# Two transformer-like layers on eight cores: x is laid down by transposes ahead of the score weights, and two of four value items get their bias on TensorE

## The diff under test

- x is put into PSUM by four transposes of an item (`xr`), with no score weights; the score products (`sc`) follow as products of 77 columns, once the item's statistics have been taken. `xr` of item 0 stands ahead of `sw`, the product that makes the score weights.
- Values of items 2 and 3: PE first multiplies an identity by the bias, spread over 512 columns, adds the projection to it, and ACT copies the result. Items 0 and 1 keep DVE's addition.
- The two tiles that need one head each for 128 queries come first (`TILES`, `EQUAL`); the pair with the mixed tile comes second.
- Turning a tile (`tu`) and multiplying by the values (`pv`) are cut into halves, the mask product (`mk`) is apart from the energies (`e`), the last transposes (`xt`) are apart from the last product (`ff`), and on DVE `op`, `e` and `dn` are cut in two each.
- All order lists are new. Written fills: 28 before, 17 after.

```diff
-WARM_UP = 9
+WARM_UP = 8
...
-TILES = [[(0, P, 0, P)], [(1, P, 0, OWN), (5, 0, OWN, OWN)], [(0, 0, 0, P)], [(1, 0, 0, P)], [(2, 0, 0, P)],
+TILES = [[(0, 0, 0, P)], [(1, 0, 0, P)], [(0, P, 0, P)], [(1, P, 0, OWN), (5, 0, OWN, OWN)], [(2, 0, 0, P)],
          [(3, 0, 0, P)], [(4, 0, 0, OWN), (6, 0, OWN, OWN)], [(7, 0, 0, OWN)]]
 NT = len(TILES)
 ROWS_OF = [sum(n for _, _, _, n in parts) for parts in TILES]
 
 PAIRS = NT // 2
-EQUAL = [OWN, P, P, OWN]
+EQUAL = [P, OWN, P, OWN]
 
 
 O_HEADS = [(0, 1), (2, 3), (4, 7), (6, 5)]
-OUT_PARTS = {1: [(0, 0, OWN, 0, P, 0), (0, OWN, P, 0, OWN, 0)],
-             0: [(1, 0, P, 0, P, 0), (2, 0, P, 0, P, 1), (0, OWN, P, OWN, OWN, 3), (3, 0, P, 0, OWN, 2), (3, 0, OWN, OWN, OWN, 3)]}
+OUT_PARTS = {1: [(1, 0, OWN, 0, P, 0), (1, OWN, P, 0, OWN, 0)],
+             0: [(0, 0, P, 0, P, 0), (2, 0, P, 0, P, 1), (1, OWN, P, OWN, OWN, 3), (3, 0, P, 0, OWN, 2), (3, 0, OWN, OWN, OWN, 3)]}
 SUMS = SEGS * OWN
...
-ORDER_PE = [("fill", 1), ("sw", 0), ("sb", 0), ("sc", 0), ("fill", 1), ("mix", 0), ("sc", 1), ("kv", 0), ("sc", 2),
-            ("pt", 0), ("x1", 0), ("fill", 1), ("fill", 1), ("fill", 1), ("fill", 1), ("fill", 1), ("fill", 1),
-            ("sc", 3), ("pt", 1), ("nt", 0), ("x1", 1), ("vp", 0), ("pt", 2), ("kp", 0), ("x1", 2), ("pt", 3),
-            ("nt", 1), ("x1", 3), ("qp", 0), ("kp", 1), ("nt", 2), ("nt", 3), ("vp", 1), ("kp", 2), ("kp", 3)]
-ORDER_DVE = [("sw", 0), ("sb", 0), ("st0", 0), ("mix", 0), ("as", 0), ("st0", 1), ("pn", 0), ("st0", 2), ("as", 1),
-             ("st1", 0), ("pn", 1), ("no", 0), ("st0", 3), ("as", 2), ("st1", 1), ("pn", 2), ("as", 3), ("pn", 3),
-             ("no", 1), ("st1", 2), ("st1", 3), ("no", 2), ("vo", 0), ("no", 3), ("vo", 1)]
-ORDER_ACT = [("sw", 0), ("ex", 0), ("kv", 0), ("pt", 0), ("ex", 1), ("no", 0), ("pt", 1), ("nt", 0), ("ex", 2),
-             ("pt", 2), ("ex", 3), ("no", 1), ("pt", 3), ("kh", 0), ("nt", 1), ("no", 2), ("qh", 0), ("no", 3),
-             ("nt", 2), ("kh", 1), ("nt", 3), ("kh", 2), ("kh", 3)]
-
-
-ORDER_POOL = [("r0", 0), ("r0", 1), ("r0", 2), ("r1", 0), ("r0", 3), ("ma", 0), ("r1", 1), ("kb", 0), ("r1", 2),
-              ("r1", 3), ("gr", 0), ("wf", 0), ("kb", 1), ("rw", 0), ("rw", 1), ("xo", 0), ("lp", 0), ("rw", 2),
-              ("xo", 1), ("rw", 3), ("lp", 1)]
-LOOP_PE = [("fill", 1), ("sc", 0), ("vp", 2), ("vp", 3), ("tu", 0), ("sc", 1), ("tu", 1), ("rr", 0), ("wf", 1),
-           ("pv", 0), ("tu", 2), ("sc", 2), ("rr", 1), ("tu", 3), ("pv", 1), ("tu", 4), ("op", 0), ("sc", 3),
-           ("tu", 5), ("rr", 2), ("zT", 0), ("pv", 2), ("tu", 6), ("e", 0, 0), ("e", 0, 1), ("tu", 7), ("rr", 3),
-           ("op", 1), ("pv", 3), ("tt", 0, 0), ("oz", 1), ("tt", 0, 1), ("rx", 0, 0), ("tp", 0, 0), ("tp", 0, 1),
-           ("zT", 1), ("rx", 0, 1), ("e", 1, 0), ("e", 1, 1), ("wt", 0, 0), ("fill", 1), ("wt", 0, 1), ("tt", 1, 0),
-           ("ff", 0), ("rx", 1, 0), ("tt", 1, 1), ("tp", 1, 0), ("rx", 1, 1), ("tp", 1, 1), ("wt", 1, 0),
-           ("wt", 1, 1), ("ff", 1), ("fill", 1), ("fill", 1), ("fill", 1), ("fill", 1), ("fill", 1), ("fill", 1),
-           ("fill", 1), ("fill", 1), ("fill", 1)]
-LOOP_DVE = [("mx", 0), ("mx", 1), ("vo", 2), ("tu", 0), ("rc", 0), ("vo", 3), ("mx", 2), ("tu", 1), ("mx", 3),
-            ("rc", 1), ("at", 0), ("tu", 2), ("mx", 4), ("tu", 3), ("mx", 5), ("wf", 0), ("at", 1), ("tu", 4),
-            ("rc", 2), ("op", 0), ("mx", 6), ("tu", 5), ("mx", 7), ("at", 2), ("rc", 3), ("tu", 6), ("e", 0, 0),
-            ("tu", 7), ("e", 0, 1), ("dn", 0, 0), ("at", 3), ("oh", 1), ("dn", 0, 1), ("op", 1), ("n1", 0, 0),
-            ("n1", 0, 1), ("e", 1, 0), ("e", 1, 1), ("uT", 0), ("dn", 1, 0), ("dn", 1, 1), ("n1", 1, 0),
-            ("n1", 1, 1), ("x3", 0), ("uT", 1), ("x3", 1), ("ff", 0), ("ff", 1)]
-LOOP_ACT = [("ex", 0), ("ex", 1), ("tu", 0), ("tu", 1), ("rr", 0), ("ex", 2), ("ex", 3), ("tu", 2), ("rr", 1),
-            ("tu", 3), ("ex", 4), ("ex", 5), ("tu", 4), ("tu", 5), ("rr", 2), ("zT", 0), ("ex", 6), ("ex", 7),
-            ("tu", 6), ("zb", 0), ("tu", 7), ("rr", 3), ("e", 0, 0), ("e", 0, 1), ("tt", 0, 0), ("tt", 0, 1),
-            ("rx", 0, 0), ("zT", 1), ("rx", 0, 1), ("zb", 1), ("e", 1, 0), ("tt", 1, 0), ("e", 1, 1), ("tt", 1, 1),
-            ("rx", 1, 0), ("rx", 1, 1), ("x3", 0), ("x3", 1)]
+ORDER_PE = [("xr", 0), ("sw", 0), ("xr", 1), ("sc", 0), ("sb", 0), ("sc", 1), ("mix", 0), ("xr", 2), ("kv", 0),
+            ("pt", 0), ("fill", 1), ("x1", 0), ("pt", 1), ("sc", 2), ("xr", 3), ("x1", 1), ("nt", 0), ("sc", 3),
+            ("kp", 0), ("vp", 0), ("pt", 2), ("pt", 3), ("nt", 1), ("x1", 2), ("x1", 3), ("qp", 0), ("kp", 1),
+            ("nt", 2), ("vp", 1), ("nt", 3), ("kp", 2), ("kp", 3)]
+ORDER_DVE = [("sw", 0), ("st0", 0), ("st0", 1), ("sb", 0), ("as", 0), ("mix", 0), ("pn", 0), ("as", 1), ("st0", 2),
+             ("pn", 1), ("st1", 0), ("as", 2), ("no", 0), ("st0", 3), ("st1", 1), ("as", 3), ("pn", 2), ("pn", 3),
+             ("no", 1), ("st1", 2), ("st1", 3), ("no", 2), ("no", 3), ("vo", 0), ("vo", 1)]
+ORDER_ACT = [("sw", 0), ("ex", 0), ("pt", 0), ("ex", 1), ("kv", 0), ("pt", 1), ("no", 0), ("nt", 0), ("ex", 2),
+             ("ex", 3), ("no", 1), ("kh", 0), ("pt", 2), ("pt", 3), ("nt", 1), ("qh", 0), ("no", 2), ("kh", 1),
+             ("no", 3), ("nt", 2), ("nt", 3), ("kh", 2), ("kh", 3)]
+
+
+ORDER_POOL = [("r0", 0), ("r0", 1), ("r0", 2), ("r1", 0), ("r0", 3), ("r1", 1), ("r1", 2), ("wf", 0), ("r1", 3),
+              ("gr", 0), ("xo", 0), ("kb", 0), ("rw", 0), ("ma", 0), ("xo", 1), ("kb", 1), ("rw", 1), ("rw", 2),
+              ("rw", 3), ("lp", 0), ("lp", 1)]
+LOOP_PE = [("vp", 2), ("sc", 0), ("fill", 1), ("vp", 3), ("tu", 0, 0), ("tu", 0, 1), ("sc", 1), ("tu", 1, 0),
+           ("rr", 0), ("wf", 1), ("tu", 1, 1), ("pv", 0, 0), ("tu", 2, 0), ("tu", 2, 1), ("pv", 0, 1), ("sc", 2),
+           ("rr", 1), ("tu", 3, 0), ("tu", 3, 1), ("pv", 1, 0), ("pv", 1, 1), ("tu", 4, 0), ("op", 0), ("tu", 4, 1),
+           ("sc", 3), ("tu", 5, 0), ("rr", 2), ("tu", 5, 1), ("zT", 0), ("pv", 2, 0), ("pv", 2, 1), ("mk", 0, 0),
+           ("tu", 6, 0), ("tu", 6, 1), ("e", 0, 0), ("mk", 0, 1), ("tu", 7, 0), ("e", 0, 1), ("tu", 7, 1), ("rr", 3),
+           ("op", 1), ("pv", 3, 0), ("pv", 3, 1), ("tt", 0, 0), ("oz", 1), ("tt", 0, 1), ("rx", 0, 0), ("tp", 0, 0),
+           ("tp", 0, 1), ("zT", 1), ("rx", 0, 1), ("mk", 1, 0), ("e", 1, 0), ("mk", 1, 1), ("fill", 1), ("e", 1, 1),
+           ("fill", 1), ("wt", 0, 0), ("tt", 1, 0), ("wt", 0, 1), ("tt", 1, 1), ("rx", 1, 0), ("tp", 1, 0),
+           ("tp", 1, 1), ("rx", 1, 1), ("wt", 1, 0), ("xt", 0), ("wt", 1, 1), ("xt", 1), ("ff", 0), ("ff", 1),
+           ("fill", 1), ("fill", 1), ("fill", 1), ("fill", 1), ("fill", 1)]
+LOOP_DVE = [("mx", 0), ("mx", 1), ("tu", 0), ("rc", 0), ("mx", 2), ("mx", 3), ("tu", 1), ("tu", 2), ("rc", 1),
+            ("wf", 0), ("at", 0), ("mx", 4), ("tu", 3), ("mx", 5), ("at", 1), ("tu", 4), ("op", 0), ("m2", 0),
+            ("rc", 2), ("cn", 0), ("mx", 6), ("tu", 5), ("mx", 7), ("tu", 6), ("at", 2), ("rc", 3), ("em", 0, 0),
+            ("es", 0, 0), ("em", 0, 1), ("es", 0, 1), ("tu", 7), ("dn", 0, 0), ("at", 3), ("oh", 1), ("ri", 0, 0),
+            ("dn", 0, 1), ("op", 1), ("m2", 1), ("cn", 1), ("ri", 0, 1), ("n1", 0, 0), ("n1", 0, 1), ("em", 1, 0),
+            ("es", 1, 0), ("em", 1, 1), ("es", 1, 1), ("dn", 1, 0), ("ri", 1, 0), ("dn", 1, 1), ("ri", 1, 1),
+            ("n1", 1, 0), ("uT", 0), ("n1", 1, 1), ("uT", 1), ("x3", 0), ("x3", 1), ("ff", 0), ("ff", 1)]
+LOOP_ACT = [("vo", 2), ("ex", 0), ("ex", 1), ("vo", 3), ("tu", 0), ("rr", 0), ("tu", 1), ("ex", 2), ("ex", 3),
+            ("tu", 2), ("rr", 1), ("tu", 3), ("ex", 4), ("ex", 5), ("tu", 4), ("tu", 5), ("rr", 2), ("ex", 6),
+            ("zb", 0), ("zT", 0), ("ex", 7), ("tu", 6), ("e", 0, 0), ("tu", 7), ("rr", 3), ("e", 0, 1), ("tt", 0, 0),
+            ("tt", 0, 1), ("rx", 0, 0), ("zT", 1), ("rx", 0, 1), ("e", 1, 0), ("zb", 1), ("e", 1, 1), ("tt", 1, 0),
+            ("tt", 1, 1), ("rx", 1, 0), ("rx", 1, 1), ("x3", 0), ("x3", 1)]
...
                 elif name == "st0":
-                    dve.wait_ge(s0_ps, i + 1)
+                    dve.wait_ge(xr_ps, i + 1)
                     moments(lambda j: x_region(i, j), stats, mv, IT * i, IT, st_done, mv_done, IT * i)
                     dve.tensor_scalar(ve[:, i], mv[:, IT * i:IT * i + IT, 1], EPS, None, ALU.add).then_inc(ve_done, 1)
                 elif name == "as":
+                    dve.wait_ge(s0_ps, i + 1)
...
+            def values_copied(i):
+
+                act.wait_ge(v_ps, i + 1)
+                act.activation(values[:, IT * i:IT * i + IT, :].rearrange("p t d -> p (t d)"), PS[:, VALUE_BANK[i], :],
+                               ACT.Copy).then_inc(v_rest, 1)
...
-                elif name == "sc":
+                elif name == "xr":
                     pe.wait_ge(ld_xT[i], 16)
                     if i == 0:
+                        pe.wait_ge(ident_ready, 1)
+                    elif i == 2:
+
```

(117 more changed lines are left out.)

1 line of the change is left out of this document (removed).

## What the kernel has to compute

```python
# x: (2, 1024, 256), ctx: (2, 77, 256), all float32
x = x + xattn0(layernorm(x), ctx)       # one head: softmax((xn @ W.T + b) @ ctx.T) @ ctx
x = x + ffn0(layernorm(x))              # self-attention of 1024 tokens, 8 heads of 32; the tokens lie in
                                        # four segments e, which use the first 256 >> e columns of
                                        # q_w, k_w, v_w (each with a bias) and of o_w
x = x + xattn1(ctx, ctx, layernorm(x))  # 16 heads of 16, keys and values from the 77 rows of ctx
x = x + x @ weight.T + pooled(x) @ disha
```

## Baseline

| what | value |
|---|---|
| median of 3 runs | 84.88 us (84.73 to 84.89) |
| the profiled execution itself | 85.12 us |
| span of its slowest core | 83.3 us (cores: 81.8 to 83.3) |
| granted TensorE clock, every core | 1.000 |
| busy: PE | 74.7 us, 90% |
| busy: DVE | 53.7 us, 64% |
| busy: ACT | 40.6 us, 49% |
| busy: POOL | 26.0 us, 31% |
| chain that ended last | PE 66%, DVE 18%, ACT 8% |
| `fill` products (with those ahead of the lists) | 28, 9.2 us busy |
| xT, four transfers of 256 KB | 5.4 us median from issue to landing, the first issued at 1.25 us |

### One profiled run, no edit

One profiled execution on the slowest core, in us unless ns is written; L12 is line 12 of the kernel. 1 busy time (PEld: TensorE's weight loads), 2 busy tenths in 40 slices (PEclk: granted clock), 3 DMA queues, 4 the chain that ended last, 5 costly groups with the idle time before them and its releaser, 6 DMA issues.

```text
span 83.3 us, 1692 instructions; the slowest of 8 cores (81.8 to 83.3 us)
## 1 busy us (share of the span) xinstructions
PE 74.7 (90%) x609; PEld 51.2 (61%) x609; DVE 53.7 (64%) x147; ACT 40.6 (49%) x102; POOL 26.0 (31%) x60
## 2 busy tenths in 40 slices
PE   4999999799799999789699978977999999989793
PEld 1369798577297986426467547456677564756650
DVE  1120279879939641107699389898699975995670
ACT  1511005236756877611938857449755344375220
POOL 6950031441997699500010150075100020000220
DMA  1988977783100012000000000000000000000003
GB/s 28 275 128 281 348 140 69 214 345 55 9 5 13 0 33 65 0 0 0 0 0 8 0 4 0 8 0 0 0 0 8 0 0 0 0 0 0 8 0 125
DMA packets 3927, 4.52 MB, mean 54 GB/s; under 512 B 1778, under 2 KB 2895, under 8 KB 3919
## 3 DMA queue, kind: packets, MB, share of 16 engines
q1 hardware_dynamic: 3631, 4.33, 20.1%
q10 hardware_dynamic: 288, 0.09, 0.7%
HBM read 3.87 MB, written 0.26 MB: 50 GB/s over the span
## 4 chain that ended last, share of the span: by engine, by line
PE 66%; DVE 18%; ACT 8%; issue 4%; POOL 1%; DVEq 0%
PE PS L841 8%; DVE neg_max L582 7%; PE PS L890 6%; PE PS L849 4%; PE PS L996 4%; PE PS L1019 4%; PE PS L983 4%; PE PS L904 3%; ACT probs L776 3%; PE PS L1099 3%; PE PS L1075 3%; PE PS L944 3%; DVE probsT L600 2%; PE PS L1084 2%; PE PS L1138 2%
## 5 line engine op out<-in xcount | busy, mean ns | idle before, releaser
L386 POOL TENSOR_TENSOR rstd<-ve,half_neg 128x2 f32<-128x2 f32 (+1 forms) x12 | 7.9, 659 | 35.2 <-DVE ve L686 24.5
L582 DVE TENSOR_REDUCE neg_max<-PS 128x1 f32<-128x1024 f32 (+1 forms) x8 | 9.7, 1217 | 4.7 <-PE PS L983 4.7
L776 ACT ACTIVATE probs<-PS,neg_max 128x1024 f32<-128x1024 f32 (+1 forms) x8 | 8.9, 1114 | 4.9 <-DVE neg_max L582 4.9
L841 PE MATMUL PS<-warm 128*128 128x512 bf16 x28 | 9.2, 469 | 2.2 <-DVE warm L506 1.2
L512 DVE BATCH_NORM_STATS2 stats<-PS 128x6 f32<-128x256 f32 x18 | 6.9, 422 | 3.0 <-PE PS L890 1.5
L996 PE MATMUL PS<-score_rhs,probs 128*128 128x128 f32 (+1 forms) x64 | 8.2, 271 | 0.6 <-ACT probs L776 0.6
L996 PEld LDWEIGHTS PS<-score_rhs,probs 128*128 128x128 f32 (+1 forms) x64 | 6.7, 140 | 3.3 <-issue 1.8
L841 PEld LDWEIGHTS PS<-warm 128*128 128x128 bf16 x28 | 3.1, 114 | 6.4 <-issue 2.2
L785 ACT ACTIVATE probsT<-PS 128x512 f32<-128x512 f32 (+1 forms) x8 | 4.5, 564 | 4.5 <-PE PS L996 4.5
L890 PE MATMUL PS<-score_rhs,xT 128*128 128x206 f32 x32 | 6.4, 343 | 0.1
L1019 PE MATMUL PS<-probsT,values 128*32 128x64 f32 (+1 forms) x160 | 4.4, 249 | 1.7 <-DVE probsT L600 1.6
(11 more groups left out here) (134 smaller groups left out, 148.9 us busy)
## 6 DMA issues: line engine op xcount, KB each, us to landing
xT<-in_xT SPq DMA_DIRECT2D x4, 256.0 KB, 5.4
w_qkv<-in_w_qkv SPq DMA_DIRECT2D x1, 832.0 KB, 9.6
w_o<-in_w_o SPq DMA_DIRECT2D x1, 512.0 KB, 12.0
w_out<-in_w_out SPq DMA_DIRECT2D x1, 512.0 KB, 12.4
w<-in_w SPq DMA_DIRECT2D x1, 256.0 KB, 3.1
out<-res SPq DMA_DIRECT2D x2, 128.0 KB, 1.7
qT<-qT SPq DMA_DIRECT2D x1, 144.0 KB, 2.4
v_b<-in_v_b SPq DMA_DIRECT2D x1, 128.0 KB, 9.4
```

What stands on the lines that cost most here:

```text
L386: return pool.tensor_tensor(dst, src, half_neg[:, 0:n], ALU.pow)
L582: dve.tensor_reduce(neg_max[0:m, t:t + 1], PS[0:m, s_banks(t), :].rearrange("p b k -> p (b k)"), X_AXIS, ALU.max, negate=True).then_inc(s_ ...
L776: act.activation(probs[0:m, t % 4, :], PS[0:m, s_banks(t), :].rearrange("p b k -> p (b k)"), ACT.Exp, bias=neg_max[0:m, t:t + 1], accum_ou ...
L841: pe.matmul(PS[:, bank, :], warm[:, 0:P], warm[:, :], start=True, stop=True)
```

## Timing with the edit

Run time went up by 1.2%.

The kernel became slower: 86.10 us median of 4 runs (85.55 to 87.03), against 84.88 us; ratio 1.0119, 95% interval 1.0063 to 1.0174. The prediction was 82.0 us, faster. (Ratios here leave out disturbed runs; that is why a ratio and a quotient of medians can differ a little.)

What follows compares the result with a forecast made beforehand. The prediction took two stretches, the front and the hand-over to self-attention, as bound by latency between engines: 84.9 - 1.5 - 0.8 - 0.6 = 82.0 us, range 80.3 to 84.2.

Steps and rivals of the forecast that it cites:

- Statistics start 3 us earlier: Front: x of item 0 needs only its transfer and an identity, so DVE's statistics start some 3 us earlier.
- The six fills' 1.46 us closes: -1.5 us: Front: of the earlier start, only the 1.46 us in which PE runs six fills while waiting is gained, -1.5 us.
- Eight score products in the first pair in place of sixteen: -0.8 us: Hand-over to self-attention: eight products of 1.14 us replace sixteen of 1.95 in the first pair, -0.8 us.
- The second claim: Second score pair: its sixteen products come behind DVE's and ACT's work.
- DVE's additions lie on the chain: -0.6 us, and the bias products fit into waits: Items 2 and 3: one DVE addition of 0.67 us leaves the chain, -0.6 us; bias products, about 1 us each, count nothing.
- Halved turns and the later last product cancel against new waits: Halved turns, earlier masks and later last product may bring some tenths, set against new waits from denser lists.
- The way to a slower time that the prediction named, at 85.8 us: Bias products and ACT copies delay first pair 2 us; item 0's scores wait for weights behind x; slower 0.09.

## Afterwards

### Why the prediction was wrong

The main cause of the loss is one that the prediction never priced: the change took out products on zeros that nobody reads (fills), and with fewer of them TensorE comes to its full pace late on some cores. Every traced core begins at about half pace. Ahead of all other products 10 fills became 8. In each of the five traced executions with 8 fills at least one core stays at half pace until after 9 us (12.5 us at the latest), in the five with 10 or 12 fills all are at full pace by 7.1 us. On the slowest core of the kernel before, the eight products of the score weights took 1.83 us (1.01 at full pace) and the next four 0.82; on the slow cores of the changed kernel the same took 1.83 and 1.32 us (0.73 at full pace), and the products behind them were slow too. The time is that of the slowest of eight cores, so one such core is enough. Two fills taken out of the kernel before, and nothing else, made it 86.19 us (ratio 1.0163, 1.0109 to 1.0216), as slow as the whole change made it (86.10 us); four more fills in the changed kernel made it 84.78 us, 1.3 us less (two of its five runs took 86.42 us, each with cores on which the granted clock dropped later, as told below). Moving the score weights ahead of x again gained nothing (86.41 us), so the order of these two is not the cause. The rest of the loss is order inside the span, 0.7 us on every core, told point by point and summed up behind the points.

The points of the prediction one by one:

- "Statistics start 3 us earlier." They did: 7.23 against 10.08 us. But what follows needs the scores too, and these wait for the score weights: on most cores they are assembled about 1 us earlier (9.6 to 10.5 us on five, against 10.6 to 11.4 us on six before), on the three that stay at half pace only at 11.9 to 13.4 us, where the slowest before had 12.18.
- "The six fills' 1.46 us closes: -1.5 us." This step failed altogether. From the assembled scores to the last keys it takes 23.5 us with or without them: they stood in time in which TensorE waited anyway. With these six taken out of the kernel before, and nothing else, the one core that had neither a drop of the clock nor a collision of DVE with POOL took 23.51 us too. They had a use: no core of the kernel before showed a mean granted clock under 1 (0 of 224), while 32 of 280 did in the seven kernels run without the six. On seven of the eight such cores that were traced, the granted clock was 0.50 for a time some 20 us into the kernel, and 1.6 us were lost; the eighth dropped at 39 us and lost 0.87 us. In the changed kernel with twelve fills ahead and six put back none of 80 did, for 0.55 us of latency.
- "Eight score products in the first pair in place of sixteen: -0.8 us." Size right for the products (1.14 against 1.95 us), but two things took most of it back: the values of item 2, made longer by the bias product, hold the first scores up by 0.8 us behind the ready keys; and the sixteen products of the second pair let its maximum come 0.73 us later behind the first. The second claim, that they hide behind the work of DVE and ACT, failed: DVE idles 1.23 us for them. Beside runs with the other parts put back, though, the new tile order as a whole was worth 0.66 us, so the price was near, but not by the path that the prediction gave.
- "DVE's additions lie on the chain: -0.6 us, and the bias products fit into waits." The wrong way round. With the additions back on DVE the stretch up to the first maximum took 0.74 us less (24.75 against 25.5 us) and the next was unchanged; the additions sat in DVE's idle time, the identity product did not sit in TensorE's. In the kernel before, the addition that the prediction put on the chain cost next to nothing as well: the score products for which DVE's next maximum waits ended at 42.86 us, and that maximum, behind the addition, began at 42.98 us.
- "Halved turns and the later last product cancel against new waits." The tail is 0.42 us shorter, the very end 0.18 longer; but an output product put between the two halves of tile 4's turn cost 0.81 us, as DVE's copy, a norm and the next maximum all stand behind the second half. With the halves together the tiles took 18.99 us in place of 19.80.

So inside the span the change cost 0.7 us (69.7 against 69.0 us from the assembled scores on), where the prediction had -2.9 us, and the earlier scores that would have paid for it (1 us) were lost on the cores that stayed at half pace. With twelve fills they are gained: 84.78 us, -0.3 us against 85.10 us of the kernel before in the same job, which is the sum of +0.7 and -1.0 us on the slowest core (11.20 against 12.18 us). The kernel before was not run with twelve. An estimate for its slowest core: two fills more, 0.43 us apart, let the score weights start at 6.35 us in place of 5.49, and at 1.01 us they end when they did, so little would be gained. The way to a slower time that the prediction named, at 85.8 us, is near the measured 86.10 us partly by luck: the bias product did hold up the first scores, but by 0.74 us and not 2, and the scores of item 0 did come late, but not because the weights stood behind x. The pace of TensorE is nowhere in it.

What stays open: which of TensorE's activity decides when a core changes its pace. On one core of the kernel before with two fills less, TensorE had no idle time from 4 to 10 us and was at half pace until about 10 us, while five others of the same execution were at full pace by 6 us. Nor was it followed up why the granted clock dropped on some cores some 20 us into a kernel without the six fills and not on others; how many of the six are needed was not tried. The Trainium skill, "TensorE: Matmul & The Clock Gate", section "What's actually happening", says that the same kernel can show different numbers of cold products from run to run; the traces agree, in that the same eight products took 1.01 us on one core and 1.83 us on another of one execution. It calls the lower level the default, which activity releases, and puts it down to an engine idle of late. The first agrees with all 80 traced cores, which begin at half pace; but the core just told of keeps the lower pace with no recorded idle time, so here idle time in the records is not the whole of it.

### What to carry to other kernels

Products on zeros are part of the design: before a change removes some, look in the trace of every core at how long a known product takes at the start, and count their cost only where the engine behind them was not waiting. Where the time is the slowest core's, price a change on the slowest core and with the spread of its start; a gain in the middle (0.8 us twice here) shows in the milestones and not in the time while one core in eight can lose 1.6 us. Before an addition is moved from one engine to another, look which of the two is idle at that very place, and keep side work out from between two halves of a task for which a chain waits.

### What was not expected of the hardware

- Half pace with a granted clock of 1.00 in the profile: 1.83 against 1.01 us for the same eight products, on cores of one execution. A drop in the middle of the kernel is shown by the granted clock (0.50 in a whole window of 2 us, less than 1.00 on both sides of it), the half pace at the start is not.
- When the pace at the start rises differs by core of one execution: from 3.8 to 12.4 us with 8 fills ahead, from 4.1 to 7.1 us with 10.
- Without its six fills the kernel before had POOL start a product 0.13 us ahead of a small DVE product, which then took 1.27 us in place of 0.32: a shift of 0.1 us cost five of eight cores 0.96 us.
